# Giving the last block's first 24 steps to the second group in an adjacency matmul with row normalisation

### Which function is being tuned?

```python
deg = jnp.clip(jnp.sum(adj, axis=1, keepdims=True) + 1.0, 1.0, None)
h_neigh = (adj @ X + X) / deg
z = jnp.concatenate([X, h_neigh], axis=1) @ W + b
out = jax.nn.relu(z)
norm = jnp.linalg.norm(out, axis=1, keepdims=True)
gnn = out / jnp.maximum(norm, 1e-12)
result = layernorm(x + gnn, axis=-1)      # eps 1e-5
```

### What does the change do?

- The second group's first 24 steps (6 chunks of 1 MB) also carry the last block as a fourth block, in the same matmuls and the same adds. The remaining 40 steps of the second group and of the last block are streamed as before, in 9 chunks of 4 steps and two of 2 each.
- The last block's share of those 24 steps gets a ScalarE copy, one matmul with W into `last_ps`, and a fold of its own for its degree. xW is made for 40 steps only, in 5 parts and not 8.
- The second group's sums are folded once ahead of its two 2-step chunks. The last of these is not added on VectorE: its degrees are 6 matmuls with ones, straight from the ring. Its degrees are taken behind the last block's chunk 0, not chunk 5.
- The variance and its epsilon are added on VectorE, and one square root serves a group (before: one a block).
- The last block's relu and its sum move from ScalarE to VectorE.

```diff
-GROUPS = (4, 3, 1)
-STEPS = ((4,) * 16, (4,) * 16, (2, 2) + (4,) * 14 + (2, 2))
-LAST = len(GROUPS) - 1
-BASE = [sum(GROUPS[:g]) for g in range(len(GROUPS))]
-X_PARTS = 8
-PART = NB // X_PARTS
+SETS = (4, 3, 1)
+LAST = len(SETS) - 1
+START = [sum(SETS[:g]) for g in range(len(SETS))]
+JOINT_STEPS = 24
+JOINT_BLOCKS = SETS[1] + SETS[LAST]
+GROUPS = (SETS[0], JOINT_BLOCKS, SETS[1], SETS[LAST])
+BASE = (START[0], START[1], START[1], START[LAST])
+SET = (0, 1, 1, LAST)
+FROM = (0, 0, JOINT_STEPS, JOINT_STEPS)
+STEPS = ((4,) * 16, (4,) * 6, (4,) * 9 + (2, 2), (4,) * 9 + (2, 2))
+PART = 8
+X_PARTS = (NB - JOINT_STEPS) // PART
...
-TURN_AT = (4, 5, 7, 9, 11, 12, 14, 16)
-PRODUCT_AT = (5, 6, 8, 10, 12, 13, 15, 17)
-START_LAST_AT = 23
+TURN_AT = (4, 6, 8, 10, 12)
+PRODUCT_AT = (5, 7, 9, 11, 13)
 NEIGHBOURS_AT = (None, 2, 1)
-DEGREES_AT = (None, 2, 5)
+DEGREES_AT = (None, 2, 0)
...
-GROUP_END = [1 + max(c.index for c in CHUNKS if c.group == g) for g in range(len(GROUPS))]
-SUMMED = GROUP_END[LAST - 1]
-HIDDEN_STEPS = ("DEG", "Z", "NORM_SQ", "RELU", "EPS_DEG", "M", "Y", "STATS", "EPS_M", "MOMENTS", "INV_STD", "SHIFT")
-LAST_STEPS = ("DEG", "Z", "EPS_DEG", "EPS_DEG_SQ", "NORM_SQ", "CROSS", "OWN_VAR", "MEAN_SHARE", "SQUARES", "M", "REST",
+GROUP_END = [1 + max(c.index for c in CHUNKS if c.set == g) for g in range(len(SETS))]
+JOINT_END = 1 + max(c.index for c in CHUNKS if c.group == 1)
+SUMMED = GROUP_END[LAST - 1] - 1
+assert len(CHUNKS) <= SUMMED + SLOTS and CHUNKS[SUMMED].steps == 2
...
                 act.wait_ge(chunk_multiplied, GROUP_END[g])
-                nc.scalar.activation(hT[g][:, :], hT_ps[g][:, 0:GROUPS[g] * P], ACT.Copy).then_inc(hT_copied, 1)
+                nc.scalar.activation(hT[g][:, 0:SETS[g] * P], hT_ps[g][:, 0:SETS[g] * P],
+                                     ACT.Copy).then_inc(hT_copied, 1)
+                if g == 1:
+                    joint = slice(SETS[g] * P, JOINT_BLOCKS * P)
+                    nc.scalar.activation(hT[g][:, joint], hT_ps[g][:, joint], ACT.Copy).then_inc(joint_copied, 1)
...
             def make_std(g):
-                act.wait_ge(tail_step, step(g, "MOMENTS"))
-                for k in own(g):
-                    last = nc.scalar.activation(std[:, k:k + 1], moments[:, k, 1:2], ACT.Sqrt, bias=eps_m[:, k:k + 1])
-                last.then_inc(std_made, 1)
+                act.wait_ge(tail_step, step(g, "VAR"))
+                nc.scalar.activation(std[:, cols(g)], var_y[:, cols(g)], ACT.Sqrt).then_inc(std_made, 1)
...
-            k = BASE[LAST]
-            act.wait_ge(tail_step, step(LAST, "Z"))
-            nc.scalar.activation(relu[:, k, :], z[:, k, :], ACT.Relu, accum_out=relu_sum[:, :]).then_inc(relu_made, 1)
...
-                part, half = sums[c.group], c.width // 2
+                part, blocks, half = sums[c.set], GROUPS[c.group], SUM_STEPS // 2
                 dve.wait_ge(chunk_landed[c.slot], c.landing)
-                src = ring[:, c.slot, 0:c.width]
+                src = ring[:, c.slot, 0:c.width].rearrange("p (s k n) -> p s k n", s=c.steps, n=P)
                 if c.number < 2:
-                    to = part[:, c.number * half:(c.number + 1) * half]
-                    nc.vector.tensor_tensor(to, src[:, 0:half], src[:, half:c.width], ALU.add).then_inc(chunk_summed, 1)
+                    to = part[:, c.number * half:(c.number + 1) * half, :, :]
+                    nc.vector.tensor_tensor(to, src[:, 0:half, :, :], src[:, half:, :, :],
+                                            ALU.add).then_inc(chunk_summed, 1)
                 else:
                     dve.wait_ge(chunk_summed, c.index)
-                    nc.vector.tensor_tensor(part[:, :], part[:, :], src, ALU.add).then_inc(chunk_summed, 1)
-            def fold_sums(g):
+                    if c.steps < SUM_STEPS:
+                        dve.wait_ge(sums_folded, c.set * FOLDS + 1)
+                    to = part[:, 0:c.steps, 0:blocks, :]
+                    nc.vector.tensor_tensor(to, to, src, ALU.add).then_inc(chunk_summed, 1)
+            def fold(g, f, blocks):
+                steps = SUM_STEPS >> f + 1
+                to = sums[g][:, 0:steps, blocks, :]
+                return nc.vector.tensor_tensor(to, to, sums[g][:, steps:2 * steps, blocks, :], ALU.add)
+            def fold_sums(g, f, added):
+                dve.wait_ge(chunk_summed, added)
+                if f:
+                    dve.wait_ge(sums_folded, g * FOLDS + f)
+                fold(g, f, slice(0, SETS[g])).then_inc(sums_folded, 1)
+            def fold_joint():
                 for f in range(FOLDS):
-                    width = (SUM_STEPS >> f + 1) * GROUPS[g] * P
                     if f == 0:
-                        dve.wait_ge(chunk_summed, GROUP_END[g])
+                        dve.wait_ge(chunk_summed, JOINT_END)
                     else:
-                        dve.wait_ge(sums_folded, g * FOLDS + f)
-                    nc.vector.tensor_tensor(sums[g][:, 0:width], sums[g][:, 0:width], sums[g][:, width:2 * width],
-                                            ALU.add).then_inc(sums_folded, 1)
+                        dve.wait_ge(joint_folded, f)
+                    fold(1, f, slice(SETS[1], JOINT_BLOCKS)).then_inc(joint_folded, 1)
...
+                after(g, "MOMENTS")
+                nc.vector.tensor_tensor(var_y[:, cols(g)], moments[:, cols(g), 1], eps_m[:, cols(g)],
+                                        ALU.add).then_inc(tail_step, 1)
...
-                nc.vector.tensor_scalar(deg[:, col], last_ps[:, D:D + 1], 1.0, None, ALU.max).then_inc(tail_step, 1)
+                nc.vector.tensor_scalar(deg[:, col], last_ps[:, D:D + 1], 1.0, 1.0, ALU.add,
+                                        ALU.max).then_inc(tail_step, 1)
...
+                nc.vector.scalar_tensor_tensor(out=relu[:, k, :], in0=z[:, k, :], scalar=0.0, in1=ones_row[:, :],
+                                               op0=ALU.max, op1=ALU.mult,
+                                               accum_out=relu_sum[:, :]).then_inc(tail_step, 1)
...
+                if c.steps < SUM_STEPS == CHUNKS[c.index - 1].steps:
+                    fold_sums(c.set, 0, c.index)
                 add_chunk(c)
                 if c.index == CENTRE_AT:
                     centre_own_x()
-                if c.number + 1 == len(STEPS[c.group]):
-                    fold_sums(c.group)
+                if c.index + 1 == JOINT_END:
+                    fold_joint()
+                if c.index + 1 in (GROUP_END[0], SUMMED):
+                    for f in range(0 if c.steps == SUM_STEPS else 1, FOLDS):
+                        fold_sums(c.set, f, c.index + 1)
                 at = c.number - ENDING_AT
-                if c.group and 0 <= at < len(ending):
-                    ending[at](c.group - 1)
+                if c.set and 0 <= at < len(ending):
+                    ending[at](c.set - 1)
...
+                if c.number == 0:
+                    pe.wait_ge(xw_copied, X_PARTS)
                 for s in range(c.steps):
                     j = c.first + s
                     for nodes in HALVES:
                         at = s * c.cols + nodes.start
-                        last = nc.tensor.matmul(last_ps[nodes, 0:D + 1], ring[:, c.slot, at:at + P // 2], xw[:, j, :],
-                                                start=False, stop=(j == NB - 1), skip_group_check=True)
+                        last = nc.tensor.matmul(last_ps[nodes, 0:D + 1], ring[:, c.slot, at:at + P // 2],
+                                                xw[:, j - JOINT_STEPS, :], start=(j == JOINT_STEPS), stop=(j == NB - 1), skip_group_check=True)
                 last.then_inc(chunk_multiplied, 1)
-            def start_last():
-                pe.wait_ge(xw_copied, X_PARTS)
-                nc.tensor.matmul(last_ps[:, 0:D + 1], identity[:, :], xw[:, BASE[LAST], :], start=True, stop=False,
...
+                if g == 1:
+                    pe.wait_ge(joint_copied, 1)
+                    nc.tensor.matmul(last_ps[:, 0:D], hT[g][:, SETS[g] * P:JOINT_BLOCKS * P], w_neigh, start=False,
+                                     stop=False, skip_group_check=True)
...
-                for k in range(GROUPS[g]):
-                    last = nc.tensor.matmul(deg_ps[:, k:k + 1], sums[g][:, k * P:(k + 1) * P], ones[:, :],
+                for k in range(SETS[g]):
+                    last = nc.tensor.matmul(deg_ps[:, k:k + 1], sums[g][:, 0, k, :], ones[:, :],
                                             start=(k == 0), stop=True, skip_group_check=True)
+                if g == 1:
+                    c = CHUNKS[SUMMED]
+                    for s in range(c.steps):
+                        for k in range(SETS[g]):
+                            at = s * c.cols + k * P
+                            last = nc.tensor.matmul(deg_ps[:, k:k + 1], ring[:, c.slot, at:at + P], ones[:, :],
+                                                    start=False, stop=True, skip_group_check=True)
```

(78 more changed lines are left out.)

8 lines of the change are left out of this document (5 added, 3 removed).

### Where does the old version spend its time?

The page is one execution under the profiler, slowest core; times in us unless marked ns, Lnnn a source line. Parts: engine busy times, 40 slices in busy tenths (PEclk is TensorE's granted clock), DMA queues, the critical chain, the costliest instruction groups (busy, mean ns, idle before and its releaser), DMA issues.

```text
span 122.4 us, 1926 instructions; the slowest of 8 cores (118.0 to 122.4 us)
## 1 busy us (share of the span) xinstructions
PE 86.6 (71%) x676; PEld 46.5 (38%) x676; DVE 75.6 (62%) x116; ACT 19.2 (16%) x44; POOL 1.0 (1%) x9
## 2 busy tenths in 40 slices
PE   0000069999999998989969999958545777972930
PEld 0000023447364353436424467423112315962930
DVE  2000044769596667866859786999976788274053
ACT  0000500031132111113211230000022201003211
POOL 3000000000000000000000000000000000000000
PEclk9999999999999999999999999999999999999595
DMA  3988999999999999999999999999999999994200
GB/s 86 249 248 263 332 329 329 329 351 332 340 332 340 361 332 329 332 345 340 346 326 347 355 339 340 338 313 357 339 321 303 331 287 360 339 294 165 83 0 11
DMA packets 7785, 36.10 MB, mean 295 GB/s; under 512 B 992, under 2 KB 1760, under 8 KB 5600
## 3 DMA queue, kind: packets, MB, share of 16 engines
q1 hardware_dynamic: 7632, 35.92, 88.3%
q10 hardware_dynamic: 144, 0.07, 0.6%
HBM read 35.72 MB, written 0.26 MB: 294 GB/s over the span
## 4 chain that ended last, share of the span: by engine, by line
SPq 57%; DMA 23%; PE 10%; issue 5%; DVE 2%; ACT 0%; DVEq 0%; ACTq 0%
SPq L218 56%; DMA ring<-adj 23%; PE last_ps L508 8%; PE hT_ps L497 1%; PE zn_ps L576 1%; PE deg_ps L588 1%; ACT hT L271 0%; SPq L211 0%; SPq L216 0%; SPq L215 0%; DVE z L431 0%; DVE out_sb L471 0%; DVE square L437 0%; DVE y L463 0%; DVE y_centred L466 0%
## 5 line engine op out<-in xcount | busy, mean ns | idle before, releaser
L497 PE MATMUL hT_ps<-ring,x_sb 128*64 128x512 f32 (+1 forms) x256 | 56.4, 566 | 27.6 <-DMA ring<-adj 27.6
L320 DVE TENSOR_TENSOR sums<-sums,ring 128x2048 f32<-128x2048 f32 (+1 forms) x28 | 56.7, 2025 | 17.4 <-DMA ring<-adj 17.3
L497 PEld LDWEIGHTS hT_ps<-ring,x_sb 128*64 128x64 f32 x256 | 17.9, 139 | 53.3 <-issue 50.4
L316 DVE TENSOR_TENSOR sums<-ring 128x1024 f32<-128x1024 f32 (+1 forms) x4 | 4.3, 1088 | 16.1 <-DMA ring<-adj 16.1
L508 PE MATMUL last_ps<-xw,ring 128*64 128x65 f32 x256 | 10.0, 245 | 3.0 <-issue 3.0
L508 PEld LDWEIGHTS last_ps<-xw,ring 128*64 128x64 f32 x256 | 9.6, 160 | 3.5 <-issue 3.3
L541 PEld LDWEIGHTS z_self_ps<-w_neigh_pair,x_pairs 128*128 128x128 f32 x64 | 7.8, 191 | 4.7 <-issue 4.7
L541 PE MATMUL z_self_ps<-w_neigh_pair,x_pairs 128*128 128x128 f32 x64 | 9.1, 285 | 0.0
L265 ACT ACTIVATE xw<-z_self_ps 128x512 f32<-128x512 f32 x8 | 4.8, 600 | 21.1 <-PE z_self_ps L541 21.1
L262 ACT ACTIVATE x_pairs<-last_ps 128x512 f32<-128x512 f32 x8 | 4.8, 596 | 11.3 <-PE last_ps L526 11.3
L526 PEld LDWEIGHTS last_ps<-identity,x_sb 128*128 128x128 f32 x32 | 3.4, 141 | 6.3 <-issue 6.3
(11 more groups left out here) (63 smaller groups left out, 31.7 us busy)
## 6 DMA issues: line engine op xcount, KB each, us to landing
ring<-adj SPq DMA_DIRECT2D x16, 1024.0 KB, 32.7
ring<-adj SPq DMA_DIRECT2D x16, 768.0 KB, 28.7
ring<-adj SPq DMA_DIRECT2D x14, 256.0 KB, 11.8
x_sb<-x SPq DMA_DIRECT2D x1, 2048.0 KB, 11.2
ring<-adj SPq DMA_DIRECT2D x4, 128.0 KB, 15.3
out<-out_sb SPq DMA_DIRECT2D x1, 224.0 KB, 2.7
params_sb<-params ACTq DMA_DIRECT2D x1, 64.0 KB, 11.4
out<-out_sb SPq DMA_DIRECT2D x1, 32.0 KB, 1.5
```

What stands on the lines that cost most here:

```text
L316: nc.vector.tensor_tensor(to, src[:, 0:half], src[:, half:c.width], ALU.add).then_inc(chunk_summed, 1)
L320: nc.vector.tensor_tensor(part[:, :], part[:, :], src, ALU.add).then_inc(chunk_summed, 1)
L497: last = nc.tensor.matmul(hT_ps[g][half * D:(half + 1) * D, 0:c.cols], x_sb[:, j, :], ring[:, c.slot, s * c.cols:(s + 1) * c.cols], start= ...
```

### What were the times without the change?

| | |
|---|---|
| measured, median of 3 (lowest to highest) | 124.5 us (124.11 to 124.91) |
| the profiled execution: its time / its slowest core's span | 124.08 us / 122.4 us |
| spans of the 8 cores | 118.0 to 122.4 us |
| PE / PEld / DVE / ACT busy | 86.6 / 46.5 / 75.6 / 19.2 us |
| bytes read from HBM | 35.72 MB, 294 GB/s over the span |

### What was predicted before the run?

The adjacency stream bounds the kernel, transfers full until about 111 us. The last ending starts at 112.5 to 113, 4.5 us earlier on core 0, about 1.8 on core 5; forecast gain 3.3, giving 121.2 us, range 119.4 to 123.8.

### What happened to the run time?

Slower: a run takes 3.5% more time than it did.

The changed kernel took 128.55 us (median of 6 runs, 128.23 to 130.04), the kernel before 124.66 us on the same chip (6 runs, 124.11 to 126.94): 1.035 times, 95% interval 1.028 to 1.042. Ratios here leave out runs over 1.5% above the fastest of their kernel; of the kernel before that can be many, so medians of all runs stand beside them.

A forecast was written before the change was run, and what follows sets the result against it.

The forecast's parts named there:

- VectorE is free at 112.5 to 113: End of the second group's chain on VectorE: done at about 112.5 to 113 us, when the last ending starts.
- TensorE ends within 0.5 us of the last landing: End of the stream: TensorE finishes within 0.5 us of the last transfer's landing, near 111.5 to 112.5 us.
- The clock has no idle time to fall in: TensorE in the last block: with the gap gone or hidden, no idle time remains in which its clock could fall.
- The second group lands near 104: Second group's transfers: land about 4.6 us later, with 1.6 MB more before them, near 104 us on core 0.
- the 5.2 us from the degrees to the end of the group's chain: Second group's ending: 5.2 us from degree to shift, as in the kernel before, with degrees some 3.5 us behind the landing.
- The gap falls away: TensorE's idle gap in the last block, taken for a program fetch: with some 60 matmuls fewer, may vanish or hide earlier.
- The way to a loss that was named: Gap comes before the second group's degrees, delaying its ending; longer joint adds hold slots a microsecond: 125.5 us, no separate chance.
- The relu on VectorE was priced at 0.15 us: Last block's ending: 3 us plus 0.15 us for the relu, starting when VectorE is free.

### Why the forecast of 121.2 us was wrong

The forecast was: the transfers end where they did, TensorE's last matmul follows within half a microsecond, VectorE is free at 112.5 to 113 us, so the kernel gains 3.3 us. It lost 3.9.

**The main cause.** The change puts the second group's degrees directly behind the last block's first chunk and gives part of them to TensorE as matmuls of one column. TensorE works in order, so a wait for VectorE's fold, then 20 records of such matmuls, stand in front of everything that is left; behind them its clock falls to half, and the second group's chain on VectorE, which needs the degrees and a product with W out of the same queue, starts late. With both choices undone, and the rest of the change kept, the kernel took 122.70 us, where the kernel before took 122.86 and the changed one, beside 123.04, 126.91. Undoing either alone gives back only 1.2 to 1.4 us of these 3.9. With the early place alone, TensorE waits up to 2.4 us for the fold, the clock fell on all eight cores as well, and the product with W comes late. With the one-column matmuls alone, taken two chunks later, the degrees come late, and VectorE ended last on seven of eight cores. VectorE was through with the second group at 116.9 and 117.1 us on the middle core, at 117.9 with both choices and at 114.6 with neither. So either choice delays that chain almost as much as both, which is why the two do not add up.

**The second cause, hidden in the measured time.** The regrouping itself makes the middle core about 2 us longer (over all runs, 120.35 us against 118.4 for the kernel before), which is nearly half of its 4.2 us in the change; the slowest core, which is the time, does not show it.

**"TensorE ends within 0.5 us of the last landing."** This step failed. I took the transfers' end for TensorE's and never added up what TensorE has to do behind the second group. On core 5, from the last block's first matmul to the end of the last one, each part up to the start of the next:

| us | before | changed |
|---|---|---|
| chunk 0 and the wait behind it | 0.93 | 1.54 |
| products with W | 0.78 | 1.90 |
| degrees | 0.76 | 2.29 |
| other chunks of the last block | 7.71 | 6.80 |
| gap without a releaser | 1.39 | none |
| sum | 11.57 | 12.53 |

24 steps fewer save about 3.1 us: 96 records at the 32 ns of full clock (3.62 us for 113). The gap saves another 1.4. The half clock takes 3.1 us back (chunk 1 in 0.88 us and not 0.62, products in 1.90 and not 1.03, the last 32 steps in 5.92 and not 3.96, when extra matmuls held the clock at 2.4 GHz), the degrees 1.5 us, the wait 0.6, and the joint part's own product the remaining 0.25: together 1.0 us more. Core 5 is one core; the others were not added up.

**"The clock has no idle time to fall in."** Wrong: it fell on all eight cores between 109 and 113.3 us, where before it did so on two ahead of the last matmul. What went before was a wait for the fold of 0.15 to 0.94 us on seven of them (on core 4 none, but waits for chunks) and matmuls of one column, which the profile counts as busy. The Trainium skill ("TensorE: Matmul & The Clock Gate", Part 1: The HAM clock gate) says that a monitor of how busy TensorE has been sets its clock. The trace bears that out in part only: 1.00 was granted on core 5 up to about 111 us and 0.50 after it, yet the profile's own count has TensorE busy for 2.15 of the 3 us before the fall. With the same 20 records taken two chunks later no core waited for the fold, and the clock fell on six, on two of them with no gap in TensorE's matmuls at all behind the last block's first one. So waiting is not needed for the fall.

**"The second group lands near 104."** An arithmetic slip, and it hid a real cost. Its last matmuls start at 101.4 us on core 0 before; 4.6 us later is 106. Measured, the last block starts at 107.99 on core 0 (before 102.72) and 107.35 on core 5 (102.94). So TensorE of core 5 starts 4.4 us later on what is behind the group, for at most 3.1 us less of it. Core 5 is near the low end: over the eight cores the last block's first matmul comes 4.3 to 7.8 us later, and 5.6 by the medians (101.9 and 107.5), a microsecond more than the transfer time that was forecast. Why more is open; by medians of two other profiled executions, with and without the regrouping, it is 4.7. With 4.4 of later start and 1.0 of longer work, TensorE of core 5 ends at 119.88 and not 114.51. The regrouping without the degree changes shows that trade by itself: VectorE is through with the second group 4.0 us later and TensorE with everything 2.3 us later than with the old grouping on the same chip, the middle core's span over all runs is 1.8 us longer (120.35 against 118.55), and only the slowest core, the measured time, stays (121.0 against 120.5 in the profiled executions). It is no gain in either reading.

**"VectorE is free at 112.5 to 113."** The step that failed here is the 5.2 us from the degrees to the end of the group's chain. The degrees came about a microsecond later than forecast (112.99 on core 6, 4.5 us behind the start of the group's last matmuls, where 3.5 were forecast), but the chain then waits 2.43 us on core 5 and 2.59 on core 6 for the product with W, which stands behind the degrees and chunk 1 on TensorE: from degrees to shift it is 7.9 us on core 5 (111.14 to 119.07). VectorE is through at 119.2 us there, TensorE at 119.88. Both ends moved together, so mending one alone gives little: with extra matmuls that kept TensorE's clock at full, VectorE ended last on all eight cores, and the kernel took 127.12 us, no less than the change's 126.91.

**"The gap falls away."** In the changed kernel it did, on every core; the reason given was only half right. By the rows it is a fetch of TensorE's program, as forecast. On core 0 before, TensorE stands from 109.3 to 112.3 us, and in the 1.8 us from 109.4 on the trace has this (transfers by queue: packets, MB, share):

```profile
q1 hardware_dynamic: 356, 0.49, 83.4%
q8 instruction: 1, 0.02, 5.7%
```

It sits at a place of the program, not of the data: in the two variants with late degrees it is back (0.65 to 1.92 us; on all eight cores without ring degrees, on five with them), 105 and 116 records before the end, which is 443 and 444 records from the start (548 and 560 in all). The changed kernel passes its record 444 as well, 12 records into its last run of 128, without a gap; that TensorE needed longer to get there is the likely reason, not shown. So shortening the program moved the gap and did not end it. The way to a loss that was named, the gap coming ahead of the second group's degrees (125.5 us), did not happen either: in the changed kernel no such gap came at all. The Trainium skill ("Runtime: NRT & Kernel Launch", Instruction fetch mechanics) says that the instructions come in blocks of 256 by a queue of the sequencer's own and that the cost is mostly hidden. Here, if the gap is that fetch, it was not: 1.0 to 3.0 us on each core of the kernel before.

**The small parts** (the last block's relu on VectorE, one square root a group). The relu on VectorE was priced at 0.15 us; from the last block's degree to the start of the output's last operation it is 2.76 us now (121.86 to 124.62), where it was 2.69 (117.61 to 120.30). One square root a group saved nothing visible. Put on the kernel before alone, they gave 123.03 us beside 122.86.

**What stays open.** How much of the loss is the clock and how much the order of the work: the one run that kept the clock up also put matmuls of its own into the queue. The one-column matmuls ran without the wait, but the wait never without any of them: with the early place alone TensorE waited 1.4 to 2.4 us and ran eight records of one column, and the clock fell on all eight cores. With neither choice it still fell on four cores, in or behind the gap and eight such records.

### What carries over to other kernels?

When a stream of transfers ends, ask what the in-order engine behind it still has to do from the moment its last big dependency lands, and add it up, start to start: bytes moved ahead of that moment delay it by their transfer time (4.4 us on core 5, 5.6 by the medians, for 4.6 of transfers) and save only their compute time (3.1). Small matmuls that stand in front of a backlog, and any wait for another engine in front of them, are priced with the clock that they leave behind: let work that is ready go first, and take the small results some chunks later. Then do the same sum for the other engine, whose chain starts from these small results: where the slack between the two ends is used up, giving time back on one of them gives nothing.

### What was not expected of the hardware?

A gap of 1.0 to 3.0 us in TensorE's matmuls, which the profile puts down to "issue", came at a fixed place of the program, together with a packet of instructions of about 16 KB (0.08 MB for five in the kernel before), while the data's transfers still ran (83.4% in those 1.8 us). In the kernel before the clock fell to half behind gaps of 2.35 and 3.03 us, and the following 113 records took 5.18 us; behind those of 1.0 to 1.8 us they took 3.62 to 4.27. The length of the gap does not decide it: in the run with the regrouping and neither degree choice the clock fell on four cores with gaps of 1.10 to 1.43 us and stayed full on two with 1.18 and 1.92; with the small parts alone it stayed full on two with 1.80 and 1.84. Nor does a gap have to come first: behind 20 records of one column it fell on two cores without one. Matmuls of 128x128 weights and one column took 110 to 133 ns a record at full clock (1.48 us for 12, 0.80 for 6), over three times the 32 ns of the last block's records with 65 columns and 64 weights wide.
